# A gated recurrence on one core: one fp32 product for three fp16 ones, the gate's bias moved into the tanh, side work laid out anew

**Trace summary.** How to read it: one execution, slowest core, us unless ns; L and a number is a source line. 1 busy time by engine, 2 the same in 40 slices (tenths; PEclk the granted TensorE clock), 3 DMA queues, 4 the chain that set the end, 5 groups by cost and what they waited for, 6 DMA issues and landing times.

```text
span 437.0 us, 13552 instructions
## 1 busy us (share of the span) xinstructions
PE 419.9 (96%) x4567; PEld 292.0 (67%) x4583; DVE 363.5 (83%) x1833; ACT 263.1 (60%) x1736; POOL 27.8 (6%) x39
## 2 busy tenths in 40 slices
PE   6999999999999999999999999999999999998896
PEld 3447767667676767667776767666676767676674
DVE  3274888888888888888888888888888888888776
ACT  2023666676767666666766566666766666666543
POOL 2000001010100001010101000010101000010000
PEclk9999999999999999999999999999999999999957
DMA  7960236351624436361515436362515345160301
GB/s 285 423 287 1 97 97 99 94 96 25 135 44 111 85 99 97 99 97 45 122 32 127 70 98 98 97 99 83 97 34 130 49 109 86 50 98 2 49 3 50
DMA packets 11452, 42.66 MB, mean 98 GB/s; under 512 B 1491, under 2 KB 2166, under 8 KB 10358
## 3 DMA queue, kind: packets, MB, share of 16 engines
q0 software_dynamic: 4176, 15.21, 22.3%
q1 hardware_dynamic: 7200, 26.58, 17.6%
q10 hardware_dynamic: 6, 0.00, 0.0%
HBM read 18.19 MB, written 23.59 MB: 96 GB/s over the span
## 4 chain that ended last, share of the span: by engine, by line
PE 91%; DVE 3%; ACT 3%; issue 1%; DMA 1%; SPq 0%; DVEq 0%; ACTq 0%
PE mlp L299 25%; PE pre_gate L442 16%; PE pre_gate L448 13%; PE mlp L333 12%; PE pre_gate L299 11%; PE mlp L274 7%; PE mlp L368 2%; DVE pre L748 2%; ACT h_hi L615 1%; PE pre_gate L480 1%; ACT pre L608 1%; DMA xT<-in_x 1%; PE pre_gate L349 1%; PE pre L274 1%; PE pre_gate L333 0%
## 5 line engine op out<-in xcount | busy, mean ns | idle before, releaser
L748 DVE TENSOR_TENSOR_SCAN pre<-zp,pre 128x64 f32<-128x64 f32 x512 | 121.5, 283 | 43.1 <-ACT pre L608 42.9
L442 PEld LDWEIGHTS pre_gate<-h_hi,wh_part 128*128 128x128 f16 x2040 | 77.8, 97 | 81.0 <-ACT h_hi L615 76.8
L615 ACT ACTIVATE h_hi<-pre 128x32 f16<-128x32 f32 x512 | 96.1, 197 | 55.0 <-DVE pre L748 54.8
L608 ACT ACTIVATE pre<-pre_gate 128x32 f32<-128x32 f32 x512 | 73.6, 182 | 83.8 <-PE pre_gate L448 73.8
L442 PE MATMUL pre_gate<-h_hi,wh_part 128*128 128x32 f16 x2040 | 102.7, 179 | 9.7 <-ACT h_hi L615 8.5
L739 DVE SCALAR_TENSOR_TENSOR pre<-h_all,leak_col,zp 128x32 f32<-128x32 f32 x510 | 105.8, 252 | 0.0
L616 ACT ACTIVATE h_all<-pre 128x32 f32<-128x32 f32 x512 | 95.2, 193 | 0.0
L448 PE MATMUL pre_gate<-h_lo,wh_part 128*128 128x32 f16 x1020 | 85.4, 182 | 0.0
L757 DVE TENSOR_TENSOR h_lo<-h_all,h_hi 128x32 f16<-128x32 f32 x510 | 81.0, 186 | 2.7 <-ACT h_all L616 2.7
L299 PE MATMUL mlp<-xT,down 128*128 128x512 f32 x120 | 68.2, 653 | 2.4 <-DMA xT<-in_x 2.4
L448 PEld LDWEIGHTS pre_gate<-h_lo,wh_part 128*128 128x128 f16 x1020 | 55.9, 97 | 7.4
(11 more groups left out here) (122 smaller groups left out, 433.6 us busy)
## 6 DMA issues: line engine op xcount, KB each, us to landing
xT<-in_x SPq DMA_DIRECT2D x16, 512.0 KB, 4.1
w<-in_W SPq DMA_DIRECT2D x8, 1024.0 KB, 15.4
out<-h_all POOLq DMA_DIRECT2D x15, 512.0 KB, 5.4
out<-z_hi SPq DMA_DIRECT2D x14, 512.0 KB, 4.9
out<-z_lo POOLq DMA_DIRECT2D x14, 512.0 KB, 5.3
wT<-in_Wt SPq DMA_DIRECT2D x1, 512.0 KB, 10.6
out<-yT SPq DMA_DIRECT2D x1, 512.0 KB, 2.6
down<-in_down SPq DMA_DIRECT2D x1, 256.0 KB, 2.8
```

Source lines behind the costliest of these rows:

```text
L442: pe.matmul(pre_gate[n % 2][m][:, s * B:(s + 1) * B], wh_part[:, w, k, m * P:(m + 1) * P], h_hi[:, k, :], start=False, stop=False, skip_gr ...
L608: act.activation(gl[c][:, :, 0], pre_gate[n % 2][c][:, s * B:(s + 1) * B], ACT.Tanh, scale=gate_scale).then_inc(gate_out, 1)
L615: act.activation(h_hi[:, c, :], pre[c][:, :, 1], ACT.Tanh, scale=0.5).then_inc(hi_made, 1)
L748: dve.tensor_tensor_scan(pre[c].rearrange("p b j -> p (b j)"), zp[:, n % 2, c, s, :, :].rearrange("p b j -> p (b j)"), gl[c].rearrange("p ...
```

**Timings so far.**

| what | measured |
|---|---|
| median of three runs | 439.58 us |
| the profiled execution: its time, its span | 438.86 us, 437.0 us |
| PE busy, PEld busy | 419.9 us (96%), 292.0 us (67%) |
| DVE busy, ACT busy | 363.5 us (83%), 263.1 us (60%) |
| idle of DVE before the scan L748, put down to ACT's gate tanh L608 | 42.9 us |
| idle of PEld before L442, put down to ACT's h_hi L615 | 76.8 us |
| one block, 190.61 to 215.05 us: its length; PE, PEld, DVE, ACT busy | 24.44 us; 24.09, 16.89, 21.70, 16.19 us |
| granted clock: that block; the last 37 us | 1.00; 0.78 |

**Computes.**

```python
# layer 0, every token for itself; a1, b1, a2, b2 are made from cond, one set for each sequence
u   = einsum('btd,bdr->btr', x, a2)
mid = gelu(x @ base_down + einsum('btr,blr->btl', u, b2))
v   = einsum('blr,btl->btr', b1, mid)
z   = x + mid @ base_up.T + einsum('bkr,btr->btk', a1, v)
# layer 1, token after token; leak = 1 - alpha
gate = sigmoid(h @ Wh.T + z_t @ Wz.T + b)
h    = tanh(h * leak + gate * z_t)
# output: z + h
```

**Change tried.** In the step, chunk 1 of h enters gate chunk 0 as one fp32 product of h_all with the scaled fp32 weights, in place of three fp16 products (two weight parts with h_hi, one with h_lo). Gate chunk 0 is then complete without h_lo of chunk 1. ScalarE makes h_all ahead of h_hi for chunk 1. The bias of the gate goes into the tanh as a bias column; the two bias products of each block (and the setup of their operands) go. Products and leak raise one count, gate_ready, so the tanh has one wait. The per-sequence projections use weight tiles of 32 columns (four at a time, with 64 moving columns) in place of 64 (two, with 128), and v's projection goes to a gate bank instead of an MLP bank. The side work of all three engines is spread differently over the steps.

```diff
 def project(q, src, g, made, bnk, c0=0):
     for k in range(C):
-        for j in range(2):
-            b0 = (2 * g + j) * TILE_B
-            mm = pe.matmul(bnk[j * P // 2:(j + 1) * P // 2, c0 + g * P:c0 + (g + 1) * P]
+        for j in range(NQ):
+            b0 = (NQ * g + j) * QB
+            mm = pe.matmul(bnk[j * QB * R:(j + 1) * QB * R, c0 + g * TB * QB:c0 + (g + 1) * TB * QB]
...
-                           start=(k == 0), stop=(k == C - 1))
+                           start=(k == 0), stop=(k == C - 1), tile_position=(0, j * QB * R))
...
 def step(n, s):
-    for k in range(C):
-        pe.wait_ge(hi_made, 2 * (t - 1) + k + 1)
-        for m in range(C):
-            for w in range(2):
-                pe.matmul(pre_gate[n % 2][m][:, s * B:(s + 1) * B],
-                          wh_part[:, w, k, m * P:(m + 1) * P], h_hi[:, k, :],
-                          start=False, stop=False, skip_group_check=True)
-    for k in range(C):
-        pe.wait_ge(lo_made, 2 * (t - 1) + k + 1)
-        for m in range(C):
-            mm = pe.matmul(pre_gate[n % 2][m][:, s * B:(s + 1) * B],
-                           wh_part[:, 0, k, m * P:(m + 1) * P], h_lo[:, k, :],
-                           start=False, stop=(k == C - 1), skip_group_check=True)
-            if k == C - 1:
-                mm.then_inc(gate_in, 1)
+    before, last = ((t - 1) // TB) % 2, (t - 1) % TB
+    pe.wait_ge(hi_made, 2 * (t - 1) + 1)
+    for m in range(C):
+        for w in range(2):
+            gate_h(m, wh_part[:, w, 0, :], h_hi[:, 0, :])
+    pe.wait_ge(h_made, 2 * t)
+    gate_h(0, wT[:, 1, :], h_all[:, before, 1, last, :])
+    pe.wait_ge(lo_made, 2 * (t - 1) + 1)
+    gate_h(0, wh_part[:, 0, 0, :], h_lo[:, 0, :], stop=True).then_inc(gate_ready[0], 1)
+    gate_h(1, wh_part[:, 0, 0, :], h_lo[:, 0, :])
+    pe.wait_ge(hi_made, 2 * t)
+    for w in range(2):
+        gate_h(1, wh_part[:, w, 1, :], h_hi[:, 1, :])
+    pe.wait_ge(lo_made, 2 * t)
+    gate_h(1, wh_part[:, 0, 1, :], h_lo[:, 1, :], stop=True).then_inc(gate_ready[1], 1)
...
 def gate_tanh(n, s):
     for c in range(C):
-        if c == 1:
-            act.wait_ge(leaked, 2 * (TB * n + s) + c + 1)
-        act.wait_ge(gate_in, 2 * (TB * n + s) + c + 1)
-        if c == 0:
-            act.wait_ge(leaked, 2 * (TB * n + s) + c + 1)
+        act.wait_ge(gate_ready[c], 2 * (TB * n + s + 1))
         act.activation(gl[c][:, :, 0], pre_gate[n % 2][c][:, s * B:(s + 1) * B],
-                       ACT.Tanh, scale=gate_scale).then_inc(gate_out, 1)
+                       ACT.Tanh, bias=half_b[:, c:c + 1], scale=gate_scale).then_inc(gate_out, 1)
...
 def state_tanh(n, s):
     for c in range(C):
         act.wait_ge(pre_made, 2 * (TB * n + s) + c + 1)
-        act.activation(h_hi[:, c, :], pre[c][:, :, 1], ACT.Tanh, scale=0.5).then_inc(hi_made, 1)
+        if c == 0:
+            act.activation(h_hi[:, c, :], pre[c][:, :, 1], ACT.Tanh, scale=0.5).then_inc(hi_made, 1)
         act.activation(h_all[:, n % 2, c, s, :], pre[c][:, :, 1], ACT.Tanh, scale=0.5).then_inc(h_made, 1)
+        if c == 1:
+            act.activation(h_hi[:, c, :], pre[c][:, :, 1], ACT.Tanh, scale=0.5).then_inc(hi_made, 1)
```

More of the change, by code:

```diff
@@ L25, with build @@
 VARIANCE = 6
-def build(nc, x, cond, small, Wt, up, down_in, w1_in, W2, b, out):
+def build(nc, x, cond, small, Wt, up, down_in, w1_in, W2, out):
     B, D = cond.shape
@@ L39, in build @@
     SH = TB // 2
-    TILE_B = BG // 2
+    QB = P // 4 // R
+    NQ = BG // QB
     assert C == 2 and G == 2 and NBLK >= 6
@@ L62, in build @@
         ident = sb("ident", [P, P])
-        mask = sb("mask", [P, 2, TILE_B])
+        mask = sb("mask", [P, NQ, QB])
         wT = sb("wT", [P, 2 * C, D])
@@ L98, in build @@
         stat = sb("stat", [B, 8])
[L99 to L102, removed]
+        small_sb = sb("small_sb", [P, 5 * C + C * B + 4 * C * R])
+        cols = small_sb[:, 0:5 * C].rearrange("p (i c) -> p i c", c=C)
+        condT = small_sb[:, 5 * C:5 * C + C * B].rearrange("p (c b) -> p c b", c=C)
+        biasT = small_sb[:, 5 * C + C * B:].rearrange("p (q c r) -> p q c r", q=4, c=C)
         leak_col = sb("leak_col", [P, C])
+        half_b = sb("half_b", [P, C])
         cT = sb("cT", [P, C, B])
@@ L108, in build @@
         xT = sb("xT", [P, 2, C, TOK])
-        u_sb = sb("u_sb", [P, G, TB, 2, TILE_B])
-        v_sb = sb("v_sb", [P, G, TB, 2, TILE_B])
+        u_sb = sb("u_sb", [P, G, TB, NQ, QB])
+        v_sb = sb("v_sb", [P, G, TB, NQ, QB])
         hid = sb("hid", [P, C, TOK])
@@ L120, in build @@
         h_lo = sb("h_lo", [P, C, B], F16)
-        s_cond_in, s_small, s_b, s_w, s_up, s_down, s_w1 = (sem(n) for n in (
-            "cond_landed", "small_landed", "b_landed", "w_landed", "up_landed", "down_landed", "w1_landed"))
+        s_cond_in, s_small, s_w, s_up, s_down, s_w1 = (sem(n) for n in (
+            "cond_landed", "small_landed", "w_landed", "up_landed", "down_landed", "w1_landed"))
         s_w2 = [[sem(f"w2_landed{i}{k}") for k in range(C)] for i in range(4)]
-        s_zero = sem("zeroed")
         s_parts = sem("weight_parts_ready")
@@ L153, in build @@
         z_hi_made, z_lo_made = sem("z_hi_made"), sem("z_lo_made")
-        gate_in, gate_out = sem("gate_in"), sem("gate_out")
+        gate_ready = [sem(f"gate_ready{c}") for c in range(C)]
+        gate_out = sem("gate_out")
         pre_made = sem("pre_made")
         hi_made, h_made, lo_made = sem("hi_made"), sem("h_made"), sem("lo_made")
-        leaked = sem("leaked")
         LAST = NBLK - 1
@@ L238, in _ @@
             pool.affine_select(out=flat, in_=flat, compare_op=ALU.is_ge, fill=0.0,
-                               base=0, pattern=[[-R, 2 * TILE_B]], channel_multiplier=1).then_inc(s_mask, 1)
+                               base=0, pattern=[[-R, BG]], channel_multiplier=1).then_inc(s_mask, 1)
             pool.wait_ge(s_mask, 2)
             pool.affine_select(out=flat, in_=flat, compare_op=ALU.is_ge, fill=0.0,
-                               base=R - 1, pattern=[[R, 2 * TILE_B]], channel_multiplier=-1).then_inc(s_mask, 1)
+                               base=R - 1, pattern=[[R, BG]], channel_multiplier=-1).then_inc(s_mask, 1)
             pool.memset(zp[:, :, :, :, :, 0].rearrange("p a c s b -> p (a c s b)"), 0.0).then_inc(s_pairs, 1)
@@ L271, in project @@
                 for k in range(C):
-                    for j in range(2):
-                        b0 = (2 * g + j) * TILE_B
-                        mm = pe.matmul(bnk[j * P // 2:(j + 1) * P // 2, c0 + g * P:c0 + (g + 1) * P]
+                    for j in range(NQ):
+                        b0 = (NQ * g + j) * QB
+                        mm = pe.matmul(bnk[j * QB * R:(j + 1) * QB * R, c0 + g * TB * QB:c0 + (g + 1) * TB * QB]
                                        .rearrange("p (s b) -> p s b", s=TB),
-                                       adapt[:, q, k, b0:b0 + TILE_B, :].rearrange("p b r -> p (b r)"),
-                                       by_batch(src[:, k, :])[:, :, b0:b0 + TILE_B],
-                                       start=(k == 0), stop=(k == C - 1))
+                                       adapt[:, q, k, b0:b0 + QB, :].rearrange("p b r -> p (b r)"),
+                                       by_batch(src[:, k, :])[:, :, b0:b0 + QB],
+                                       start=(k == 0), stop=(k == C - 1), tile_position=(0, j * QB * R))
                 if g == G - 1:
@@ L287, in project_x, with project_hid @@
                 project(2, xT[:, n % 2, :, :], g, u_made, bnk, c0)
-            def project_hid(n, g, bnk=mlp[0]):
+            def project_hid(n, g, bnk=None):
                 if g == 0:
                     pe.wait_ge(hid_made, 4 * (n + 1))
[L292 to L296, removed]
+                    wait(pe, gate_out, 2 * TB * (n - 1))
+                project(1, hid, g, v_made, pre_gate[n % 2][0] if bnk is None else bnk)
             def product(out_cols, weights, src, m, k, start=False, stop=False):
@@ L319, in up_base @@
                 for part in parts:
[L320 to L325, removed]
+                    if part == "hh":
+                        if k == 0:
+                            pe.wait_ge(z_made, 4 * n)
+                        pe.wait_ge(hid_hi_made, 4 * (n - 1) + 2 * (max(k, m) + 1))
                     if part == "hl":
@@ L361, in gate_z @@
                 made = z_lo_made if part == "hl" else z_hi_made
+                first = part == "hh" and k == 1
+                if first:
+                    wait(pe, gate_out, 2 * TB * (n - 1))
                 pe.wait_ge(made, 4 * (n - 1) + 2 * (2 - k))
-                parts_product(pre_gate[n % 2][m][:, :], wz_hi, wz_lo, z_hi[:, k, :], z_lo[:, k, :], m, k, part)
+                parts_product(pre_gate[n % 2][m][:, :], wz_hi, wz_lo, z_hi[:, k, :], z_lo[:, k, :], m, k, part,
+                              start=first)
             def keep_busy():
@@ L374, in side_work @@
                     project_hid(n + 1, 1)
```

(132 more changed lines are left out.)

20 lines of the change are left out of this document (removed).

**Forecast.** Two limits were said to alternate, TensorE and the loop through ScalarE and VectorE. 14 steps at about 1.45 us and two at 1.6 make 23.5 a block, 0.9 less; over 14 blocks 12.6 less: 427 us, range 416 to 440.

**Effect.** Change in run time: +1.4%.

The kernel after takes 445.69 us (median of four runs, 444.28 to 446.23) beside 439.66 us of the kernel before on the same chip: a ratio of 1.0135, 95% interval 1.0109 to 1.0161. It became slower by 6.0 us. The profiled execution took 444.28 us and has a span of 442.6 us.

What follows compares the result with a forecast made beforehand.

Steps and rivals of the forecast that it cites:

- the sum of the loop: In steps limited by ScalarE and VectorE: gate's tanh 0.05 to 0.1 us earlier, so about 1.45 us a step.
- the earlier gate: Gate 0 skips the second h_lo, h_all comes 0.09 us earlier: the tanh starts 0.05 to 0.1 us earlier.
- the terms for TensorE and for the last blocks: TensorE-bound step 1.40 instead of 1.52 us; setup and last blocks change by under 1 us.
- That TensorE bounds some steps: Steps with TensorE late: recurrent products 0.34 us plus side work 1.18 us were said to set the 1.52 us.
- the new layout: Takes a 512-column product out of four steps: longest ordinary side work 1.18 to about 0.91 us, step 1.40 instead of 1.52.
- the smaller projection tiles: In the two projection steps of a block: little expected from smaller weight tiles, steps stay about 1.6 us.
- setup and last blocks: Outside the 14 blocks summed: the setup and the last blocks change by under 1 us.
- The strongest way to the other side: fp32 product takes its whole 0.24 us in the loop, side work 0.08 us later: near 446 us; slower had chance 0.21.

**Why the prediction was wrong.**

**What decided the outcome.** A faster kernel of 427 us was forecast, and it became slower by 6.0 us. The main cause is the bias column in the gate's tanh. The profile has 258 ns for this tanh after the change and 182 before, and it lies in the loop of every one of the 256 steps. With the column alone taken out of the kernel after (the bias is then left out), the tanh is back at 182 ns, the step falls from 1.517 to 1.44 us and the time from 445.69 to 425.54 us; with a column of zeros alone put into the kernel before, the time rises from 439.83 to 460.05 us. Both are 20 us, 0.08 us a step.

The Trainium skill has this price, in "ScalarE: Activation LUTs", under "What ACT_TABLE_LOAD costs": each [128,1] pointer operand of an ACTIVATE adds about 93 ns. The trace agrees in kind and has 76 ns in the mean.

**The step that failed** is the sum of the loop. The prediction took the step from 1.53 to about 1.45 us by the earlier gate, and the bias column that comes into the tanh of this very loop has no term in it: it was put at nothing, without a reason. It costs 0.08 us a step. Without the column the sum nearly comes out: a typical block takes 23.37 us where 23.5 were forecast, the kernel 425.54 where 427 were. That closeness is in part luck, since the terms for TensorE and for the last blocks were wrong, as told below. No run has the fp32 product together with the bias products that TensorE had before, so what that kernel would take is open. The price could be had without the change: in the profile of before, an activation of the setup with a bias column took 284 ns on a tile of the same size, 102 ns more than the gate's tanh, though with another function and another place to write to.

**The earlier gate** was right in size, and in that the gate no longer waits for the second h_lo. The fp32 product was put at 0.24 us and the tanh 0.05 to 0.1 us earlier; the trace has 0.25 us and 0.08 us (from scan to tanh 1.30 us before, 1.22 after). But what the tanh then waits for at the full clock is not the fp32 product, as forecast: it is VectorE's leak, which starts at 206.44 us and takes about 0.25, and the tanh starts at 206.73. With the fp32 product and its order undone in the kernel after, the step took 1.60 us and the kernel 459.43 us. The column takes all of that gain back: the same 1.517 us a step before and after is a gain and a loss of like size.

**That TensorE bounds some steps** was wrong of the kernel before. The prediction saw the recurrent products start late behind a long side work and took that for the limit. But the late products run without waits between them, in 0.34 us, where those that wait for their operands take 0.50 (from 204.49 to 204.99 us in the kernel before), and the step gets no longer for it. In the kernel before nearly all steps take 1.51 or 1.52 us, the four with 1.18 us of side work like the one with only half an adapter, in which TensorE waits 0.28 us for h_hi, and the zero column brought them all to 1.60. The 0.12 us a step that the new layout was to bring in those four steps had nothing to save. For the same reason it did not matter that the smaller projection tiles brought more than forecast: the projection of x took 1.03 us from its start to the next product before, 0.59 after. Without the bias column most steps take 1.44 us, and those with four products of 512 columns as side work still 1.47 to 1.50; in two of these the trace has the tanh waiting for TensorE's products (0.20 and 0.21 us), so its room seems to count there, which no run tested. The rest of the change doesn't show in a typical step: the kernel before with the zero column, and the kernel after with the fp16 products back, both take 1.60 us.

**What was not forecast at all: the rest of the loss.** With the loop's step unchanged, smaller terms make the 5.6 us between the spans. The setup brought 1.3 us in the two profiled executions. The first step of each block takes 1.75 instead of 1.52 us, since the product put into it waits for a piece of hid that ScalarE makes late, and the step's own products come after it: their operand was made at 192.14 us and they start at 192.52. That is 3.0 us over 13 blocks; with that product moved to the next step those blocks took 2.8 us less and the kernel 442.39 us, 3.3 less. In the last two blocks, where four transposes of a step stand in for most of the side work, TensorE's granted clock falls to 0.50 (1.2 GHz), in the kernel before too (0.50 from 416 to 422 us). In block 15 the fp32 product takes 0.45 us there instead of 0.25, now in the loop: steps take 1.75 us, and the block lost 2.5 us. With fp16 products the step rose only from 1.60 to 1.62 us at that level. Block 14 lost 1.0 us in one step of 2.48 us, in which side work at the lower level took 1.75 us, 1.00 at the higher. This is not the fp32 product's doing in the main: with fp16 products that block had a step of 2.21 or 2.22 us, both in the kernel before with the zero column and in the kernel after with the fp32 product undone. In the profiled execution of the kernel before, the clock fell only in block 15; why it fell already in block 14 in these three stays open. The prediction put setup and last blocks together at under 1 us.

**The strongest way to the other side** was named with 446 us, by an fp32 product that fills TensorE and the loop. The time was met, but not for that reason: with that product undone the kernel is 13.7 us slower still.

**What to carry to other kernels.**

In a recurrence, price every operand that a change gives to an instruction of the loop, not only the instructions it takes away: a bias column that took two products a block off TensorE cost 0.08 us in each of 256 steps. Test whether an engine bounds a step by the distance between the steps, not by how late its work starts; steps of equal length under unequal side work speak against it, here against a share of 91% of the chain of waits that the profile puts down to TensorE. Making one operation of the loop longer settles it. Before moving work to a place in an in-order queue, look up when its last input is made, and what stands behind it.

**What the runs showed of the hardware.**

- A tanh of 128x32 from PSUM to PSUM took 182 ns with no bias column and 258 ns with one, also where the column is zero.
- An fp32 product of 32 columns took 0.25 us to the next start at the granted clock of 1.00 and 0.45 at 0.50. Steps with fp16 products alone went from 1.60 to only 1.61 or 1.62 us between the same two levels, in the kernels with the bias column.
- A projection of 16 products with weight tiles of 32 columns took 0.59 us from its start to the next product, the same work as 8 with 64 columns 1.03 us.
